# A selector matmul over 128 rows, 96 of them zeros, in place of 32

### Which function is being tuned?

```python
logits = t @ gate_w.T                       # t: 2048 x 256, 16 experts
probs = jax.nn.softmax(logits, axis=-1)
topv, topi = jax.lax.top_k(probs, 6)
topv = topv / jnp.sum(topv, axis=-1, keepdims=True)
cw = jnp.zeros((T, E), t.dtype).at[jnp.arange(T)[:, None], topi].add(topv)
g = jnp.einsum('td,eid->eti', t, eg_w)      # 176 channels per expert
u = jnp.einsum('td,eid->eti', t, eu_w)
hh = jax.nn.silu(g) * u
routed = jnp.einsum('eti,edi,te->td', hh, ed_w, cw)
shared = jax.nn.silu(t @ sg_w.T) * (t @ su_w.T) @ sd_w.T
```

### What was edited?

`cwT` gets 128 partitions in place of 32. GpSimd fills all of it with zeros once, ahead of its steps for the last pair of attention heads; ScalarE writes the weights into the first 32 rows as before, and waits for that fill ahead of the first. The selector matmul takes all 128 rows of both operands. The rows of the stationary selector beyond the first 32 were loaded before the change too, and hold zeros.

```diff
-            cwT = sb("cwT", [SELP, NT * P], F32R, early)
+            cwT = sb("cwT", [P, NT * P], F32R, early)
...
+        cw_pad = sem("cw_pad")
...
-                    nc.tensor.matmul(CW_PS[:], wm[0][j][0:SELP, WSPLIT:WT], cwT[:, group_of(g)],
+                    nc.tensor.matmul(CW_PS[:], wm[0][j][:, WSPLIT:WT], cwT[:, group_of(g)],
                                      start=True, stop=True).then_inc(c_done, 1)
...
             def weight_rows(g):
                 act.wait_ge(cw_T, g + 1)
-                nc.scalar.activation(cwT[:, group_of(g)], R_PS[0:SELP, :], copy).then_inc(cwT_ready, 1)
+                if g == 0:
+                    act.wait_ge(cw_pad, 1)
+                nc.scalar.activation(cwT[0:SELP, group_of(g)], R_PS[0:SELP, :], copy).then_inc(cwT_ready, 1)
...
+            nc.gpsimd.memset(cwT[:].bitcast(F32), 0.0).then_inc(cw_pad, 1)
             for j in range(STEPS):
                 attention_step(PAIRS - 1, j, False, last=True)
```

### What did one profiled run look like?

How to read it: one execution, slowest core, us unless ns; L and a number is a source line. 1 busy time by engine, 2 the same in 40 slices (tenths; PEclk the granted TensorE clock), 3 DMA queues, 4 the chain that set the end, 5 groups by cost and what they waited for, 6 DMA issues and landing times.

```text
span 1071.2 us, 16905 instructions
## 1 busy us (share of the span) xinstructions
PE 1037.6 (97%) x6320; PEld 885.0 (83%) x6320; DVE 610.4 (57%) x1741; ACT 416.6 (39%) x1060; POOL 164.5 (15%) x136
## 2 busy tenths in 40 slices
PE   5979999999999999999999999999999999999996
PEld 3669999999999999999998777777777777778875
DVE  6665656556565655656567765544545454545456
ACT  2477343343534334352465554322322242233233
POOL 0002112221221222122131200200210030012000
PEclk9989999999999999999999999999999999999998
DMA  8000000000000000000000200200020001000011
GB/s 302 20 11 20 21 10 21 20 20 10 20 20 10 20 20 20 10 10 1 2 1 1 87 1 1 87 1 1 1 86 0 0 17 68 0 0 1 1 40 39
DMA packets 10681, 27.22 MB, mean 25 GB/s; under 512 B 1297, under 2 KB 3730, under 8 KB 10002
## 3 DMA queue, kind: packets, MB, share of 16 engines
q1 hardware_dynamic: 10642, 26.70, 6.8%
HBM read 24.60 MB, written 2.10 MB: 25 GB/s over the span
## 4 chain that ended last, share of the span: by engine, by line
PE 91%; DVE 5%; ACT 2%; issue 1%; DMA 0%; POOL 0%; SPq 0%; DVEq 0%; ACTq 0%
PE bank L284 72%; PE bank L352 5%; PE bank L433 5%; PE bank L515 3%; PE bank L359 3%; PE bank L297 2%; DVE hh_lo L1115 1%; PE bank L299 1%; DVE stats L873 1%; DVE xs L1093 0%; DMA w_row<-in_aw 0%; DVE hT_lo L930 0%; DVE xs L916 0%; PE bank L316 0%; ACT prob L635 0%
## 5 line engine op out<-in xcount | busy, mean ns | idle before, releaser
L635 ACT ACTIVATE prob<-prob,nbias 128x128 f32<-128x128 f32 x256 | 99.7, 391 | 190.3 <-DVE nbias L979 190.2
L284 PE MATMUL bank<-hT_hi,wm_hi 128*128 128x512 f32 x400 | 158.9, 397 | 0.4 <-ACT silu L724 0.4
L284 PE MATMUL bank<-hT_hi,wm_lo 128*128 128x512 f32 x400 | 157.8, 394 | 0.0
L284 PE MATMUL bank<-hT_lo,wm_hi 128*128 128x512 f32 x400 | 157.4, 393 | 0.0
L1101 DVE TENSOR_TENSOR gated<-bank,silu 128x512 f32<-128x512 f32 x100 | 68.9, 689 | 122.3 <-PE bank L284 113.7
L737 ACT ACTIVATE hh_hi<-hid 128x512 fp32r<-128x512 f32 x88 | 55.6, 632 | 210.8 <-DVE hid L1111 210.8
L789 POOL TENSOR_TENSOR prob<-prob,rinv 128x512 f32<-128x512 f32 x64 | 66.6, 1041 | 383.1 <-DVE rinv L991 383.1
L284 PE MATMUL bank<-wm_hi,hh_hi 128*128 128x256 f32 x400 | 121.9, 305 | 2.0 <-DVE hh_lo L1115 1.9
L284 PE MATMUL bank<-wm_lo,hh_hi 128*128 128x256 f32 x400 | 112.8, 282 | 0.0
L284 PE MATMUL bank<-wm_hi,hh_lo 128*128 128x256 f32 x400 | 112.7, 282 | 0.0
L284 PE MATMUL bank<-hT_hi,w_qk_hi 128*128 128x512 f32 x256 | 111.2, 434 | 0.0
(11 more groups left out here) (142 smaller groups left out, 2233.6 us busy)
## 6 DMA issues: line engine op xcount, KB each, us to landing
raw_m<-in_w_moe SPq DMA_DIRECT2D x5, 2240.0 KB, 8.3
raw_qk<-in_w_att SPq DMA_DIRECT2D x16, 256.0 KB, 3.0
ctx_sb<-in_ctxT SPq DMA_DIRECT2D x4, 512.0 KB, 8.4
xT_sb<-in_xT SPq DMA_DIRECT2D x4, 512.0 KB, 8.9
raw_v<-in_w_att SPq DMA_DIRECT2D x8, 256.0 KB, 3.0
raw_o<-in_w_att SPq DMA_DIRECT2D x8, 256.0 KB, 3.0
out_x<-xn SPq DMA_DIRECT2D x3, 512.0 KB, 2.9
out_x<-xn SPq DMA_DIRECT2D x2, 256.0 KB, 2.2
```

What stands on the lines that cost most here:

```text
L284: mm = nc.tensor.matmul(out_ap, stat(a), mov(b), start=first and n == 0, stop=last and n == total - 1, **kw)
L635: ins = nc.scalar.activation(prob[:, b, :], prob[:, b, :], ACT.Exp, bias=nbias[:, b:b + 1], scale=SCALE, accum_out=rowsum[:, b:b + 1])
```

### How long did it take before?

| What | Value |
|---|---|
| Time, median of 3 runs (lowest to highest) | 1078.34 us (1073.06 to 1082.67) |
| Span of the profiled execution | 1071.2 us, granted TensorE clock 0.993 |
| TensorE (PE) busy | 1037.6 us, 97% |
| VectorE, ScalarE, GpSimd busy | 57%, 39%, 15% |
| The chain of waits that ended last | PE 91%, VectorE 5%, ScalarE 2% |
| Selector matmuls, L515 | 88, mean of one 494 ns, 43.5 us busy |

### What did the forecast say?

The prediction took TensorE to bound the stage of the experts, 97% busy. From 1078 us it took off 88 x 0.40 = 35 us, with one or two microseconds of the fill perhaps reaching TensorE: 1044 us, range 1036 to 1055.

### What happened to the run time?

Faster: a run takes 3.4% less time than it did.

The kernel after takes 1038.70 us (median of 4 runs, 1038.37 to 1048.05) against 1078.34 us; the ratio is 0.9655, with a 95% interval of 0.9600 to 0.9709. The span of the profiled execution fell from 1071.2 to 1037.0 us, by 34.2 us.

What follows compares the result with a forecast made beforehand.

Steps and rivals of the forecast that it cites:

- the switch of TensorE from 128 rows to fewer and back: Around the selector in 88 routed steps: going to 32 rows and back costs 0.40 us each, 35 us in all.
- The rival: At the selector: other operands or the wait ahead make the gaps, not its rows; time stays at 1078 or 1080 us; chance 0.04.
- the fill of `cwT` with zeros: On GpSimd, once: some 4 us, delaying one normalisation of the probabilities; one or two microseconds may reach TensorE.
- the first of the five passes over the experts: In the stage of the experts: it also waits on routing and may give back less than its share; no size given.

### Why was the prediction right?

**The main cause.** The gain is the switch of TensorE from 128 rows to fewer and back, which the kernel made around the selector, the matmul over `cwT`, in each of its 88 routed steps. With all 128 rows the stretch from the matmul ahead of the selector (the last up matmul) to the second one behind it (the second down matmul) fell from 0.98 to 0.58 us; 88 x 0.40 = 35.2 us, and the span fell by 34.2 us. The prediction had named this and had read the 0.40 us from a step without a selector (0.35 us for the same stretch) and the spacing of a plain matmul (0.23 us).

**That it is the switch, and not the rows as such,** is shown by three runs. With the 32-row selector issued twice in each step, the stretch grew by only 0.23 us to 1.21 us: a second 32-row matmul next to the first costs what a 128-row one costs. With 64 rows nothing was gained (0.99 us per stretch; 1.0011 of the time before, 0.9983 to 1.0040). With 96 rows nearly all of it was (0.60 us per stretch, 0.9697 of the time before). The steps shown are no exceptions: over the 74 routed steps laid out like them, the timelines give a median stretch of 0.97 us before and 0.58 after, 0.98 with 64 rows, 0.58 with 96, and 1.21 with the 32-row selector twice. So the price does not grow with the rows left out; 32 and 64 rows pay in full, 96 and 128 not at all. Other row counts were not run. TensorEngine Tiling (Array Packing) in the Trainium skill lists under Available Configurations row tilings of 32 and of 64 rows beside the whole array, and under Key Properties says that changing the mode drains TensorE. The kernels with 32, 64, 96 and 128 rows agree, in that 32 and 64 pay for a switch among 128-row matmuls and 96 doesn't.

**That it lay on the path:** TensorE was 97% busy before and is 97% busy now, and the chain of waits lies on it for 91% in both. With the 128-row selector issued twice, the stretch grew by another 0.23 us to 0.81 us, and the time from the first selector to the end by 22.9 us, so a matmul added to the step still shows in the end.

**The rival,** that the other operands or the wait ahead of the selector made the gaps, is refuted: the kernel after has the same operands but for their rows, and TensorE the same waits, and the gaps are gone. TensorE: Matmul & The Clock Gate in the Trainium skill, in the table on why this matters, says that a single matmul over 32 rows takes as long as one over 128. The doubled selectors agree, with 0.23 us for a second one of 32 rows and 0.23 us for one of 128; what decided the time was the neighbours.

**Of two side terms, one was sized too high and one came true.** The prediction put the fill of `cwT` with zeros at some 4 us, from the rate of a multiplication on GpSimd, with one or two microseconds reaching TensorE. The fill took 1.81 us, and TensorE's wait for the normalised probabilities did not grow: 1.0 us in all before, 0.4 us after. The prediction also held that the first of the five passes over the experts may give back less than its share, since it waits on routing, and put no figure on that. It did give back less. These are the first selector and the one that opens the second pass, 20 steps later (timelines of PE, first before, then after):

```profile
579.19 0.49 PE L515 MATMUL bank<-cwT,wm_hi 32*128 32x512 f32 x1
681.51 0.49 PE L515 MATMUL bank<-cwT,wm_hi 32*128 32x512 f32 x1
```

```profile
579.39 0.39 PE L516 MATMUL bank<-cwT,wm_hi 128*128 128x512 f32 x1
675.31 0.40 PE L516 MATMUL bank<-cwT,wm_hi 128*128 128x512 f32 x1
```

The pass took 102.32 us before and 95.92 after, 6.40 us less, where 20 x 0.40 would be 8.0. Part of the rest can be seen in new or longer waits of the kernel after:

```profile
600.44 0.19 PEld L285 LDWEIGHTS bank<-hT_hi,wm_hi 128*128 128x128 f32 x1 [0.30 <-ACT silu L727]
670.98 0.38 PE L285 MATMUL bank<-wm_hi,hh_hi 128*128 128x256 f32 x1 [0.60 <-DVE hh_lo L1119]
```

At the first, ScalarE comes late to the step's silu: just ahead of it, from 595.41 to 599.77 us, it does the exponentials of the routing logits and a square root, with three table loads of 1.28 us each. The kernel before has the same work there, but TensorE came later and did not wait. At the second, TensorE waited 0.17 us before. So in the first pass, TensorE ran ahead of the other engines in places; over all passes 34.2 of the 35.2 us arrived.

**The forecast of 1044 us against 1038.7.** The medians differ by 39.6 us, the spans by 34.2 us. The spread of the runs of either kernel is larger than the 5 us between the two: the kernel before ran between 1073.06 and 1082.67 us, the changed one between 1038.37 and 1048.05. The lowest runs differ by 34.7 us, as the sum says. In 13 later runs the kernel before fell into two groups, seven runs between 1072.91 and 1073.76 us and six between 1078.28 and 1079.08, with a median of 1073.76; the changed kernel's 1038.70 us is 35.1 us below that. The forecast was counted down from 1078.34 us, the median of three runs, which happened to lie in the upper group, so most of the 5 us is the luck of those three runs and not a term of the sum.

### What carries over to other kernels?

Where a matmul over a few rows stands alone among matmuls over all 128, its price is read from the starts around it and not from its own length: compare the stretch with the same stretch in a step that lacks it, and with the spacing of a plain matmul. If the difference is there and TensorE bounds the stage, pad the contraction with zeros up to the row setting of the neighbours; in this kernel 96 rows did, 64 didn't. If the padding can't be had, put the small matmuls side by side, since here a second one next to the first paid no second switch.

### What did the runs show that was not expected?

Single executions differ by 5 to 9 us in the opening of the kernel, ahead of anything that was changed. The runs of the kernel before differ among themselves as well, with two groups some 5 us apart. The same four matmuls over `wsum`, in the opening of the kernel with 128 rows and then of the one with 96 (timelines of PE):

```profile
44.94 1.13 PE L298 MATMUL bank<-wsum,xT_sb 128*128 128x256 f32 x4
```

```profile
51.06 2.08 PE L298 MATMUL bank<-wsum,xT_sb 128*128 128x256 f32 x4
```

The busy time by window, first of the kernel with 128 rows, then of the one with 96 (the window and its length in us, the busy time and count of PE, PEld, DVE, ACT and POOL, the granted clock, the DMA share and GB/s):

```profile
32.00:48.00 16.00, 16.00 (x65) 10.97 (x63) 10.66 (x44) 5.55 (x13) 2.50 (x2) 1.00 0.10 34
```

```profile
32.00:48.00 16.00, 16.00 (x44) 10.72 (x44) 6.75 (x30) 3.38 (x8) 2.49 (x2) 1.00 0.09 34
```

Both are busy throughout at a granted clock of 1.00, yet one starts 65 matmuls and the other 44. The lag is complete soon after: the first matmul over `w_qk_hi`, the next stage, starts at 64.2 us with 128 rows and at 73.7 with 96. The first selector came 9.0 us later, and in other runs 5 to 6 us (584.6 with 64 rows, 585.0 with the 128-row selector twice, against 579.4). Why TensorE was quick earlier in some executions was not tried. For small differences, the time from the first instruction that the change touches to the end is the better measure.
